# Weights in eighths, later loads, bound matmuls ahead of the turning, and the tail's banks from 0

### What is the reference?

```python
def attn(x, Wq, Wk, Wv, Wp):                # 16 heads of 64
    q, k, v = (heads(x @ W) for W in (Wq, Wk, Wv))
    attn = softmax(q @ k.T / 8)
    return x + merge(attn @ v) @ Wp

def ffn(x, weight, aux_weight1, aux_weight2, bias):
    return tanh(x @ weight @ aux_weight1 @ aux_weight2 + bias)

x = L0_attn_x                               # (8, 2048, 1024) f32
x = x + attn(layernorm(x), Wq, Wk, Wv, Wp)
x = x + ffn(layernorm(x), weight, aux_weight1, aux_weight2, bias)
```

### What does the change do?

The first two big weights are loaded in eighths instead of quarters: four at once, the other twelve one in each of the first twelve steps (before: two quarters at once, the other six one in every second step). The slices of pair 2 are issued in the program's chunk 5 of pair 0 instead of chunk 1, and the bias in pair 1, chunk 3. A guard's matmuls go ahead of the turning of the same step, and what VectorE reads of them after it. In the last pair the output projections begun early are (4,1), (5,0), (5,1) instead of (4,0), (4,1), (5,0). The tail's ring of banks begins at bank 0 instead of bank 7 (fl).

```diff
         def guard1(p, b, own):
...
-            need(VE, g_mm[(1, p)], g_in.get("gm_read"))
-            g_in["gm"] = bank_free[b] = s_ve.inc(VE.tensor_reduce(
-                gm[:], bank[b][:, GA:GA + 2 * NT].rearrange("p (n t) -> p n t", n=2), AX.X, ALU.max))
+            def evict():
+                need(VE, g_mm[(1, p)], g_in.get("gm_read"))
+                g_in["gm"] = bank_free[b] = s_ve.inc(VE.tensor_reduce(
+                    gm[:], bank[b][:, GA:GA + 2 * NT].rearrange("p (n t) -> p n t", n=2), AX.X, ALU.max))
+            return evict
...
-        for i in range(4):
-            for got, dst, sems, wn in ((A_in, bufA, d_A, "w1t"), (B_in, bufB, d_B, "w2")):
-                if i == 0:
-                    got.append(load_quarter(dst, sems, wn, i, []))
+        def load_eighth(got, dst, sems, wn, k, after):
+            need(GP, *after)
+            got[k // 2] = sems[k // 2].inc(GP.dma_start(dst[:, 1024 * k:1024 * (k + 1)],
+                                                        big_d[wn][:, 1024 * k:1024 * (k + 1)]))
+        for k in range(NK):
+            for args in ((A_in, bufA, d_A, "w1t", k), (B_in, bufB, d_B, "w2", k)):
+                if k < 2:
+                    load_eighth(*args, [])
                 else:
-                    quarters.append(lambda t, got=got, dst=dst, sems=sems, wn=wn, i=i: got.append(
-                        load_quarter(dst, sems, wn, i, [t])))
-        bias_in = d_b.inc(GP.dma_start(biasb[:], bias_d.partition_broadcast(128)))
+                    quarters.append(lambda t, args=args: load_eighth(*args, [t]))
...
-                for t, fh in ((4, 0), (4, 1), (5, 0)):
+                for t, fh in ((4, 1), (5, 0), (5, 1)):
                     units.append(unit_wp_early(t, fh))
...
-            if (c, step) == (1, 0) and p + 2 < NP:
+            if (p, c, step) == (1, 3, 0):
+                bias_in = d_b.inc(GP.dma_start(biasb[:], bias_d.partition_broadcast(128)))
+            if (c, step) == (5 if p == 0 else 1, 0) and p + 2 < NP:
                 for n in (1, 0, 2):
                     need(GP, proj_mm[(n, p)])
                     w_in[(n, p + 2)] = load_slice(n, p + 2)
-            if quarters and step % 2 and (step == 1 or p == 0):
-                quarters.popleft()(pv_mm[t0 - 1])
+            if quarters and (step == 1 or p == 0):
+                quarters.popleft()(pv_mm.get(t0 - 1))
...
+            evict = guard(p + 1, PV0, False) if guard and p + 1 < NP else None
             if step in (1, 2) and prev[0] >= 0:
                 turn_half(*prev, step - 1)
...
-            if guard and p + 1 < NP:
-                guard(p + 1, PV0, False)
+            if evict:
+                evict()
...
         ring["banks"] = list(range(8))
-        ring["i"] = FL0
+        ring["i"] = 0
```

More of the change, by code:

```diff
@@ L304, in guard2, with evict @@
                                                       start=own, stop=True, skip_group_check=True))
[L305 to L310, removed]
+            def evict():
+                need(VE, mm, g_in.get("g2_read"))
+                m = g_in["g2"] = s_ve.inc(VE.reduce_max(g2[0:2, :], bank[b][0:2, TA:TA + 128], axis=AX.X))
+                if not own:
+                    need(VE, m)
+                    m = s_ve.inc(VE.memset(bank[b][:, TA:TA + 128], 0.0))
+                bank_free[b] = m
+            return evict
         def guard3(p, b, own):
@@ L315, in guard3, with evict @@
                                                       start=own, stop=True, skip_group_check=True))
-            need(VE, mm, exp_done.get(p - 2))
-            cb_in[p] = bank_free[b] = s_ve.inc(VE.tensor_copy(cb[p % 2][:], bank[b][:, GA:GA + 1]))
+            def evict():
+                need(VE, mm, exp_done.get(p - 2))
+                cb_in[p] = bank_free[b] = s_ve.inc(VE.tensor_copy(cb[p % 2][:], bank[b][:, GA:GA + 1]))
+            return evict
         fold = {"w12": [], "w123": {}}
@@ L721, in build_program @@
             next(values)
-        guard1(0, next_bank(), True)
+        guard1(0, next_bank(), True)()
         for t in range(BATCH):
             emit_qk(t)
-        guard2(0, next_bank(), True)
+        guard2(0, next_bank(), True)()
         for _ in range(8):
             next(values)
-        guard3(0, next_bank(), True)
+        guard3(0, next_bank(), True)()
         run(values)
@@ L735, in build_program @@
             w_in[(n, 1)] = load_slice(n, 1)
-        A_in, B_in = [], []
-        for i in range(4):
-            for got, dst, sems, wn in ((A_in, bufA, d_A, "w1t"), (B_in, bufB, d_B, "w2")):
-                if i == 0:
-                    got.append(load_quarter(dst, sems, wn, i, []))
-                else:
-                    quarters.append(lambda t, got=got, dst=dst, sems=sems, wn=wn, i=i: got.append(
-                        load_quarter(dst, sems, wn, i, [t])))
-        bias_in = d_b.inc(GP.dma_start(biasb[:], bias_d.partition_broadcast(128)))
+        A_in, B_in = [None] * 4, [None] * 4
+        def load_eighth(got, dst, sems, wn, k, after):
[6 more added lines that the diff above has]
+                    load_eighth(*args, [])
+                else:
+                    quarters.append(lambda t, args=args: load_eighth(*args, [t]))
         need(VE, xn_in[NT - 4], xn_in[NT - 2])
```

### Where does the old version spend its time?

How to read it: one execution, slowest core, us unless ns; L and a number is a source line. 1 busy time by engine, 2 the same in 40 slices (tenths; PEclk the granted TensorE clock), 3 DMA queues, 4 the chain that set the end, 5 groups by cost and what they waited for, 6 DMA issues and landing times.

```text
span 697.4 us, 22351 instructions; the slowest of 8 cores (692.7 to 697.4 us)
## 1 busy us (share of the span) xinstructions
PE 651.5 (93%) x9076; PEld 435.4 (62%) x9190; DVE 286.1 (41%) x750; ACT 596.4 (86%) x604; POOL 125.1 (18%) x163
## 2 busy tenths in 40 slices
PE   4799889999999999999999999999999999899997
PEld 4566666667666766676667666766667666444443
DVE  4753323333334333433333333333433354666554
ACT  3567979999999999999999999999999999443544
POOL 8641100000000001000000000003000022566654
PEclk9999999999999999999999999999999999999999
DMA  8965920111010006410111010032330000344333
GB/s 240 295 98 94 156 50 2 17 17 17 3 17 2 3 2 105 80 18 1 18 17 18 2 17 2 3 92 93 61 63 2 3 1 4 122 150 151 122 121 122
DMA packets 13492, 41.91 MB, mean 60 GB/s; under 512 B 1616, under 2 KB 2000, under 8 KB 13392
## 3 DMA queue, kind: packets, MB, share of 16 engines
q0 software_dynamic: 5904, 15.21, 13.8%
q1 hardware_dynamic: 7200, 25.17, 10.6%
q10 hardware_dynamic: 288, 0.10, 0.1%
HBM read 46.76 MB, written 8.39 MB: 79 GB/s over the span
## 4 chain that ended last, share of the span: by engine, by line
PE 89%; issue 4%; DMA 2%; DVE 1%; ACT 1%; POOL 1%; SPq 0%; DVEq 0%; ACTq 0%; POOLq 0%
PE sc L374 19%; PE pv L400 18%; PE fl L219 14%; PE fl L257 8%; PE sc L580 5%; PE fl L326 4%; PE fl L345 4%; PE sc L478 4%; PE fl L478 4%; DMA aoT<-x 2%; PE sc L219 2%; PE fl L580 1%; PE pv L425 1%; PE pv L580 1%; PE pv L293 1%
## 5 line engine op out<-in xcount | busy, mean ns | idle before, releaser
L386 ACT ACTIVATE P<-sc,cb 128x1024 bf16<-128x1024 f32 x512 | 523.6, 1126 | 17.3 <-PE sc L374 14.7
L400 PEld LDWEIGHTS pv<-v,P 128*128 128x128 bf16 x4096 | 157.1, 98 | 46.5 <-issue 0.2
L400 PE MATMUL pv<-v,P 128*128 128x65 bf16 x4096 | 167.0, 193 | 0.0
L374 PE MATMUL sc<-qT,kT 64*128 64x256 bf16 x2048 | 157.5, 272 | 4.2 <-ACT P L386 2.5
L374 PEld LDWEIGHTS sc<-qT,kT 64*128 64x128 bf16 x2048 | 78.7, 94 | 29.2 <-issue 6.9
L428 DVE CAST aoT<-pv 128x128 bf16<-128x128 f32 x126 | 36.0, 286 | 77.3 <-PE pv L425 75.8
L257 PE MATMUL fl<-wv,S 128*128 128x128 bf16 x960 | 64.2, 220 | 0.0
L591 ACT ACTIVATE S<-S 128x512 f32<-128x512 f32 x30 | 18.9, 631 | 51.7 <-DVE S L587 51.7
L257 PEld LDWEIGHTS fl<-wv,S 128*128 128x128 bf16 x960 | 54.2, 98 | 12.3 <-issue 12.1
L219 PE MATMUL fl<-S,wq 128*128 128x512 bf16 x196 | 51.7, 380 | 4.7 <-issue 4.7
L219 PE MATMUL fl<-S,wk 128*128 128x512 bf16 x175 | 46.2, 380 | 4.1 <-issue 4.0
(11 more groups left out here) (138 smaller groups left out, 620.7 us busy)
## 6 DMA issues: line engine op xcount, KB each, us to landing
xs<-x SPq DMA_DIRECT2D x22, 512.0 KB, 5.9
out<-S SPq DMA_DIRECT2D x15, 512.0 KB, 2.9
aoT<-x SPq DMA_DIRECT2D x8, 512.0 KB, 10.4
wk<-wqkv POOLq DMA_DIRECT2D x8, 256.0 KB, 8.1
wq<-wqkv POOLq DMA_DIRECT2D x8, 256.0 KB, 6.0
wv<-wqkv POOLq DMA_DIRECT2D x8, 256.0 KB, 4.7
bufA<-w1t POOLq DMA_DIRECT2D x4, 512.0 KB, 10.0
bufB<-w POOLq DMA_DIRECT2D x4, 512.0 KB, 11.0
```

What stands on the lines that cost most here:

```text
L374: ins = TE.matmul(sc[s][:, 512 * h + QC * i:512 * h + QC * (i + 1)], kT[p % 2][64 * h:64 * (h + 1), 128 * m:128 * (m + 1)], qT[p % 2][64 * ...
L386: exp_in[t] = s_se.inc(SE.activation(P[t % NPB][:], sc[s][:], AF.Exp, bias=cb[p % 2][:], scale=0.125))
L400: ins = TE.matmul(bank[PV0][:, col:col + 65], P[t % NPB][:, off:off + 128], v[p % 2][:, VW * (2 * m + h):VW * (2 * m + h) + 65], start=(u ...
```

### How long did it take before?

| what | value |
|---|---|
| measured time, median of 3 runs | 697.9 us (697.02 to 698.15) |
| the profiled execution's own time | 698.99 us |
| its span, slowest core (6) / all cores | 697.4 us / 692.7 to 697.4 us |
| TensorE / ScalarE busy | 651.5 us (93%) / 596.4 us (86%) |
| VectorE / GpSimd busy | 286.1 us (41%) / 125.1 us (18%) |
| chain that ended last | PE 89%, issue 4%, DMA 2% |
| DMA share by slices of 17.4 us, the first six | 8 9 6 5 9 2 (tenths) |
| quarters of the two weights over pair 0, issued at | 60.27, 64.36, 68.36, 72.42, 76.47, 80.58 us |
| slices of pair 2, issued from / of pair 3 (keys, queries), from | 64.88 us / 81.10 us |
| bias, 512 KB, issue to landing | 13.5 us |

### Faster or slower?

The edit hardly moved the run time (-0.45%).

The changed kernel takes 695.42 us (median of 20 runs) against 698.36 us for the kernel before in as many runs beside it. The ratio is 0.9955, 95% interval 0.9946 to 0.9965: faster by 0.45%, about 3 us. The profiled execution took 694.11 us, its slowest core (core 1) 692.6 us.

The account below looks back on a forecast made before the run. From 56 to 598 us TensorE was taken as the bound, ScalarE's exponentials almost as full. Terms 2.8 + 1.0 + 2.0 = 5.8 us, less 0.6 for waits that reappear, gave 692.7 us, range 690.0 to 696.0.

Parts of the forecast that it names:

- the loads over the first pair of heads: Pair 0: bias and pair 2's slices leave the stretch before 81 us; first gap gone, second halved, about 2.8 us.
- The guards, forecast 1 us: Pair 6, the only one reordered: two waits of 0.54 us for the turning's copy go, 1 us.
- The end, forecast 2 us: Transition to the tail: full unit and bank 0 remove most of the 1.72 and 1.35 us waits, 2 us.
- The first half: Pair 0: the first gap, a 1.75 us stand of TensorE within a tile's score matmuls, would be gone.
- The step that failed: Pair 0: the second gap, 2.18 us and 8 us after the first, would be halved.
- The way to slower that the forecast named: Five bunched slices delay two fetches, drop slowest core's clock (3 us more); tile order eats tail's gain: 700 us, slower 0.04.
- the reading on which the forecast was built: Pair 0: with DMA full from 78 to 92 us, TensorE's gaps were read as late instruction fetches.
- up to 5 us with the clock: Pair 0: gain of about 2.8 us, up to 5 with the granted clock, whose fall cost about 1.3 us over one step.

### Why was the prediction right in two terms and wrong in one?

The forecast was 692.7 us, in a range of 690 to 696 us; measured were 695.42 us. The side and the range were right, the gain was put at about 5 us and is 3. The measured time lies only 0.6 us below the upper end of the range: the largest of the three terms, the loads over the first pair of heads, gave nothing that can be told from scatter, and the other two came out close to their forecasts. That the range held owes something to its width.

**The main cause of the gain: guards and tail.** With the loads put back as before, and the guards, the early projections and the tail's ring left changed, the kernel took 695.49 us, ratio to before 0.9950 (0.9935 to 0.9966); the full change has 0.9955 (0.9946 to 0.9965). So the loads, the larger part of the change, add nothing that can be measured in the time. On the mean of the cores the span fell by 3.3 us, 1.2 of them in the next to last pair (the guards), 1.9 after the last exponential (early projections and ring) and 0.2 in the first pair (the loads).

**The guards, forecast 1 us.** Two waits of 0.54 us in the next to last pair were to go, because the matmuls of a guard (the bound on the next pair's scores) no longer stand behind VectorE's copy of the turning (the transpose of a finished result, which uses the same bank). That pair became 1.2 us shorter (68.0 to 66.8 us, mean of the cores), also with the loads of before. Only two of the 21 guard calls inside the pairs share their step with a turning, the first and third of this pair. Reading which steps have both gave the size.

**The end, forecast 2 us.** Two waits, of 1.72 and 1.35 us, for the one bank that the fillers share (bank 7) were to go for the most part. From the start of the last exponential to the end it takes 101.0 instead of 102.9 us. With the ring alone put back to bank 7, 1.1 us of these 1.9 came back: the tail's first unit then waits 0.94 us until VectorE has read the bank that the last filler wrote. The other 0.8 us go with the choice of early projections (by difference; not run alone). Before, a unit of one matmul ran there, and the next unit, in the same bank, stood 1.72 us until VectorE had read it. Now the unit there has its full eight matmuls and fills the last two steps, so no other filler follows it in that bank. It doesn't hide its own reading: with the tail begun in that bank again, the next unit waited for it.

**Pair 0 (the first pair of heads, eight chunks of queries), forecast 2.8 us, measured 0.2 us.** This is the term that failed. Two moments in which TensorE stood, near 82 and near 90 us, were to go, the first wholly and the second by half. The first half held: less was queued ahead of 81 us, and the gap near 82 us shrank (1.5 to 0.4 us on the mean of the cores), so chunk 3 fell from 9.7 to 8.6 us. The step that failed is that the gap near 90 us would be halved. It grew from 1.5 to 2.2 us, and chunk 4 rose from 10.0 to 10.8 us. The sum also took both gaps from the slowest core (1.75 and 2.18 us), where they were longer than on the mean core. It had the cause in hand: five slices of 256 KB, of the weights of pairs 2 and 3, which follow at once behind the last of the big weights (in the changed kernel from 80.84 to 82.92 us), with DMA full for an estimated 8 us. It then priced that at half a gap, although by that estimate DMA was full until 89 to 91 us, where the gap begins. And the estimate was short: the last packet of these loads ended at 95.0 us (mean of the cores) against 91.4 us before. There was no ground for half. The way to slower that the forecast named, bunched slices that delay two fetches and drop the clock on the slowest core while the tile order eats the tail's gain, came in part: one gap grew, and the clock fell on two cores, the slowest among them, but the tail lost nothing.

That the bunch is the cause is shown: with one wait added that really holds the slices until their step, issued at 98.6 us, chunks 3 and 4 took 8.3 us each, pair 0 was 2.8 us shorter than with the full change, and the gap near 90 us was gone on all eight cores. The grain is not the cause: with quarters in place of eighths and the slices late, the kernel took 695.69 us with chunk 4 at 10.5 us.

**What TensorE waits for.** The traces show the packets of the queue for instructions. Core 1 of the changed kernel, the DMA queues from 80.5 to 87.5 us (columns: packets, MB, share of 16 engines):

```profile
q0 software_dynamic: 434, 0.79, 84.8%
```

and from 87.5 to 89.5 us:

```profile
q0 software_dynamic: 150, 0.28, 92.4%
q8 instruction: 1, 0.02, 4.8%
```

With the slices held, the same core from 80.5 to 87.5 us:

```profile
q0 software_dynamic: 277, 0.49, 46.5%
q8 instruction: 1, 0.02, 0.8%
```

In the first, one packet of instructions runs from 87.84 to 89.40 us, and TensorE goes on at 90.97 us; in the second it is through at 85.95 us, and there is no gap. The other cores say the same. The gap near 90 us stands before the same weight load, the 941st, on every core of every profile, and the one near 82 us before the 818th, 123 loads earlier; the queue q8 carries 75 such packets in a run of 9190 weight loads, one for every 123. On the 40 cores of the five kernels without the added wait, TensorE stood 0.8 to 3.5 us before that load and went on 0.9 to 1.7 us after a packet of q8 had ended; on the eight cores with the slices held, the packet had ended 1.8 to 3.2 us before that load, and the gap was nothing. So the traces show TensorE waiting there for its instructions, the reading on which the forecast was built. No run changed the number or size of the instructions, and why the packet comes late behind a deep queue of loads is not shown. The Trainium skill, "Runtime: NRT & Kernel Launch", section "Instruction fetch mechanics", has the sequencer fetch blocks of 16 KiB on a DMA queue of its own, at a cost that is "mostly hidden". The queue and its packets of 0.02 MB agree with this case's traces; hidden it is not here, with a gap of 2.18 us while DMA is full.

**The clock.** After a gap the granted clock can fall to 0.50, the level of 1.2 GHz, as on core 1 of the changed kernel from 92 to 94 us. Near 90 us it fell on one of eight cores in the profile before, on two in the changed kernel, on four and three in the two variants that keep the bunch (ring put back, quarters), and on none with the slices held or with the loads of before (with the slices held, two cores fell later, near 147 us, after the gap there). A core with such a fall takes about 12 us for chunk 4 (11.9 and 12.2 in the changed kernel) against 10.4 us on the mean of its other six. As the metric is the slowest core, one such core is enough to set the time. The forecast had "up to 5 us with the clock" as a bonus. Instead the fall near 90 us was seen on 9 of 24 cores in the three profiles with the bunch and on 1 of 24 in the three without.

**Why holding the slices wasn't worth 2.8 us in the time.** That kernel took 693.83 us, 1.6 us below the full change. The intervals of the two ratios, 0.9914 to 0.9955 and 0.9946 to 0.9965, overlap; the spans of all cores, averaged over the executions that the ratios use, differ more clearly (689.8 us, 689.5 to 690.2 in six executions, against 691.6 us, 690.5 to 693.1 in 19). The added wait put pair 3's slices and the bias together at 133 us, and pair 5's slices among quarters of the third weight; in the profile pairs 1 and 3 lost 1.2 and 0.9 us on the mean core, with a gap of 2.10 us on core 1 at 146 us.

### What carries over to other kernels?

A place in the program isn't a place in time: a load issues when its queue comes to it and its own waits are met, so a load that is to be late needs a wait that makes it late, and what then stands behind it in the queue has to be looked at too. When a gap is put down to a full DMA, estimate until when DMA stays full after the change, and price the gap in full if that lies behind it. Take the gap from all cores and not from the slowest alone. Waits of about 1 us for a single PSUM bank, at the point where fillers end and a ring begins, are cheap to read from the timeline and came out as forecast.

### What did the runs show of the hardware that was not expected?

On one core with the five slices held back, a DMA share of 0.94 from 75 to 80 us, with 256 KB issued every 2 us, stopped TensorE not at all (on the other cores at most 0.42 us by 90 us). In the changed kernel five loads of 256 KB issued within 2.1 us cost the same core a gap of 2.18 us some 6 to 8 us later, at a share of 0.95 to 1.08. In these traces the depth of what is queued goes with the gap, and not the share by itself.

The gaps near 82 and 90 us can be recognised as waits for instructions: they stand before the same weight load on every core, within a run of like matmuls, the loads are idle by "issue", and where TensorE stood over 1 us a packet of the instruction queue ended 0.9 to 1.7 us before it went on.
